# Two stages of an attention stack put into one block of programs, with projections moved across the seam between layers

**Profile.** The page is one execution under the profiler, slowest core; times in us unless marked ns, Lnnn a source line. Parts: engine busy times, 40 slices in busy tenths (PEclk is TensorE's granted clock), DMA queues, the critical chain, the costliest instruction groups (busy, mean ns, idle before and its releaser), DMA issues. The chain is left out here.

```text
span 333.4 us, 6610 instructions; the slowest of 8 cores (330.1 to 333.4 us)
## 1 busy us (share of the span) xinstructions
PE 292.1 (88%) x2304; PEld 258.3 (77%) x2304; DVE 211.4 (63%) x576; ACT 197.7 (59%) x532; POOL 152.6 (46%) x204
## 2 busy tenths in 40 slices
PE   5899998689899999987889999999879796988766
PEld 5677776458899999985879999999768674765455
DVE  0489998546788877864378877878540143878320
ACT  8589998244766766665256766666443251687342
POOL 7355952327657788782169577663600202000000
PEclk9979999969999999999599999999999999999969
DMA  4799345052547655563055566991300001500000
GB/s 136 175 337 332 128 147 205 0 161 94 201 147 222 208 188 161 204 220 128 1 188 144 196 205 174 262 328 70 129 1 2 0 0 39 214 0 2 0 3 16
DMA packets 10514, 44.75 MB, mean 134 GB/s; under 512 B 1137, under 2 KB 2161, under 8 KB 9202
## 3 DMA queue, kind: packets, MB, share of 16 engines
q1 hardware_dynamic: 7890, 30.17, 27.5%
q0 software_dynamic: 2448, 13.63, 12.9%
q10 hardware_dynamic: 144, 0.52, 0.6%
HBM read 44.19 MB, written 0.13 MB: 133 GB/s over the span
## 5 line engine op out<-in xcount | busy, mean ns | idle before, releaser
L1635 ACT ACTIVATE wide_psS<-wide_psS,wide_nmax 128x257 f32<-128x257 f32 x64 | 28.4, 444 | 44.8 <-DVE wide_nmax L1691 44.8
L1353 POOL TENSOR_TENSOR wide_qkv<-wide_qkv_full,wide_qkv 128x768 fp32r<-128x768 f32 x22 | 40.1, 1844 | 2.0 <-DMA wide_qkv<-in_qkv 1.8
L1458 POOL TENSOR_TENSOR wide_v<-wide_v_full,wide_v 128x512 fp32r<-128x512 f32 x16 | 20.6, 1288 | 27.4 <-ACT wide_v L1629 27.4
L939 ACT ACTIVATE gqa_Sm<-gqa_Sm,gqa_nmax 128x256 f32<-128x256 f32 x64 | 31.9, 502 | 2.0 <-DVE gqa_nmax L1054 1.7
L1674 DVE SCALAR_TENSOR_TENSOR wide_qk<-wide_psQ,first_a,wide_qk 128x512 fp32r<-128x512 f32 x32 | 23.9, 746 | 11.1 <-ACT wide_qk L1622 11.1
L1569 PE MATMUL wide_psC<-wide_PT,wide_v 128*128 128x256 f32 x192 | 30.4, 294 | 0.0
L1546 PE MATMUL wide_psS<-wide_qk 128*128 128x258 f32 x192 | 29.4, 286 | 0.5 <-DVE wide_Pr L1701 0.5
L1622 ACT ACTIVATE wide_qk<-wide_psQ,first_a 128x512 fp32r<-128x512 f32 x32 | 22.0, 689 | 12.0 <-PE wide_psQ L1509 11.7
L1701 DVE TENSOR_SCALAR wide_Pr<-wide_psS,wide_rec 128x256 f32<-128x256 f32 x64 | 28.0, 480 | 1.1
L1580 PE MATMUL wide_psO<-wide_wo,wide_ctxT 128*128 128x256 f32 x192 | 25.9, 282 | 0.8 <-DVE wide_ctxT L1712 0.8
L1546 PEld LDWEIGHTS wide_psS<-wide_qk 128*128 128x128 f32 x192 | 25.7, 191 | 1.1 <-DVE wide_Pr L1701 0.9
(11 more groups left out here) (254 smaller groups left out, 760.3 us busy)
## 6 DMA issues: line engine op xcount, KB each, us to landing
wide_qkv_full<-in_qkv SPq DMA_DIRECT2D x16, 768.0 KB, 4.5
wide_qkv<-in_qkv POOLq DMA_DIRECT2D x11, 768.0 KB, 5.0
wide_wo_full<-in_wo SPq DMA_DIRECT2D x16, 256.0 KB, 3.8
wide_qkv_last<-in_qkv POOLq DMA_DIRECT2D x5, 768.0 KB, 4.7
value_rows<-in_bv SPq DMA_DIRECT2D x2, 1024.0 KB, 11.1
learned_value_rows<-in_bias_v SPq DMA_DIRECT2D x2, 1024.0 KB, 14.8
mlp_w<-in_w_fc SPq DMA_DIRECT2D x2, 1024.0 KB, 12.7
mlp_w<-in_mlp_w SPq DMA_DIRECT2D x2, 1024.0 KB, 7.7
```

The lines of the kernel that those rows point to most:

```text
L939: nc.scalar.activation(Sm[:, m % SM, at], Sm[:, m % SM, at], ACT.Exp, bias=nmax[:, m % SM, x:x + 1], scale=-1.0, accum_out=sums[:, m // (2 ...
L1353: pool.tensor_tensor(self.qkv[g % self.QKV_RING][:, 1, piece], self.qkv_full[:, g % 2, piece], self.qkv[g % self.QKV_RING][:, 0, piece].bi ...
L1635: nc.scalar.activation(psS[:, n % RING, 0:KS], psS[:, n % RING, 0:KS], ACT.Exp, bias=nmax[:, n % 4:n % 4 + 1], accum_out=sums[:, h % 2, qt ...
```

**Starting point.**

| | before |
|---|---|
| median of 3 runs | 334.04 us (333.17 to 334.12) |
| the profiled execution, its own time | 335.16 us |
| its span on the slowest core | 333.4 us (cores: 330.1 to 333.4 us) |
| mean granted TensorE clock, by core | 0.963 to 0.969 |
| TensorE matmuls (PE), busy | 292.1 us, 88% of the span, 2304 instructions |
| TensorE weight loads (PEld), busy | 258.3 us, 77% |
| VectorE (DVE), busy | 211.4 us, 63% |
| ScalarE (ACT), busy | 197.7 us, 59% |
| GpSimd (POOL), busy | 152.6 us, 46% |

**Reference program.**

```python
# grouped attention: 32 query heads of 8 features, 8 key heads
q, k, v = x @ Wq + bq, ctx @ Wk + bk, ctx @ Wv + bv
x = layer_norm(softmax(q k^T / sqrt(8) + mask) v @ Wo + bo + x) * gamma + beta
...
# wide layers i = 1, 2: D = 256, H = 16 heads of K = 128 features
h = layer_norm(x, ln_scale, ln_offset)
qh = (h @ wq + bq).reshape(b, q_len, H, K)
kh = (ctx @ wk + bk).reshape(b, t, H, K)      # the context, the same in both layers
vh = (ctx @ wv + bv).reshape(b, t, H, K)
kh = concatenate([kh, bias_k]); vh = concatenate([vh, bias_v])     # one learned key and value
weights = softmax(einsum('bqhk,bthk->bhqt', qh, kh) / sqrt(K))
ctx_out = einsum('bhqt,bthk->bqhk', weights, vh).reshape(b, q_len, H * K)
x = x + ctx_out @ wo + bo
...
# then an MLP, an attention of one head, one of 16 small heads, and a last MLP
```

**Change tried.**

1. The grouped attention and both wide layers become one block; each engine runs the program of the first and then that of the wide layers, with no meeting of engines between. PSUM banks and one SBUF tile are shared by hand. GpSimd prepares the learned keys of both layers at the start.
2. Keys and values, which need the context alone, are made in the drains of the stage before. After the grouped attention's output: keys of heads 0 and 1 and values of pair 0, and after the norm's transposes keys of head 2. At the end of the first wide layer: keys of heads 0, 1 and 2 and values of pairs 0 and 1 of the second.
3. The queries of heads 0 and 1 are made together, in two banks (psQ and psO), first with the products that need only the high part of the normalised x, then the rest; then the queries of head 2; then the first scores. The row of the output's bias is added with the first output.
4. ScalarE writes the high part of the norm's result itself, straight from PSUM, and VectorE makes only the low part.
5. Inside a turn, the probabilities of head i-1 are turned ahead of the projection of head i+2, on TensorE, ScalarE and VectorE alike; ScalarE takes the context before it copies output weights.

```diff
-        if self.parts is not None:
-            for c in range(KC):
-                dve.wait_ge(self.hT_ready, c + 1)
-                link(nc.vector.tensor_copy(self.parts[0][:, c, :], self.hT[:, c, :]))
-                nc.vector.tensor_tensor(self.parts[1][:, c, :], self.hT[:, c, :], self.parts[0][:, c, :].bitcast(F32),
-                                        ALU.subtract).then_inc(self.parts_ready, 1)
+    def low_parts(self, dve):
+        for c in range(KC):
+            dve.wait_ge(self.hT_ready, c + 1)
+            self.nc.vector.tensor_tensor(self.parts[1][:, c, :], self.hT[:, c, :], self.parts[0][:, c, :].bitcast(F32),
+                                         ALU.subtract).then_inc(self.parts_ready, 1)
...
+        if self.parts is not None:
+            for c in range(KC):
+                act.wait_ge(self.transposed, c + 1)
+                scaled(self.parts[0][:, c, :], c).then_inc(self.high_ready, 1)
         for c in range(KC):
             act.wait_ge(self.transposed, c + 1)
...
+            scaled(self.hT[:, c, :], c).then_inc(self.hT_ready, 1)
...
+    def values_at(self, layer, i):
+
+        if i == 0:
+            return [1] if layer == 0 else []
+        if layer == 0 and i == self.H - 1:
+            return [self.PAIRS]
+        return [self.PAIRS * layer + (i + 1) // 2] if i % 2 == 1 and 3 <= i < self.H - 1 else []
+
+    def keys_at(self, layer, i):
+
+        h = {self.H - 2: self.H, self.H: self.H + 2}.get(i)
+        return [h] if layer == 0 and h else []
...
+        def bank_free(job):
+            if job >= 2:
+                pe.wait_ge(s.qk_lo, job - 1)
...
+        def queries(h0):
+            last = self.together(h0)[-1]
+            bank_free(self.job("q", last))
+            pe.wait_ge(self.normed[h0 // H].high_ready, KC)
+            for half, h in enumerate(self.together(h0)):
+                project(h, 0, self.place("q", half), h_parts, LOW_LAST[0:2])
+            pe.wait_ge(self.normed[h0 // H].parts_ready, KC)
+            for half, h in enumerate(self.together(h0)):
+                ins = project(h, 0, self.place("q", half), h_parts, LOW_LAST[2:])
+            ins.then_inc(s.qk_done, 1)
...
-            if first is not None:
-                pe.wait_ge(first.ready, 1)
-            pe.wait_ge(w.qkv_split, 2 * (p0 + 1))
-            keys(0)
-            pe.wait_ge(bo_in, 32)
-
-            nc.tensor.matmul(psO[:, :], ones, bo_row.unsqueeze(1).broadcast_to([1, NT, D]), start=True, stop=False)
-            normed.tensor(pe)
-
-            values(0, range(NT // 2))
-            queries(0)
-            values(0, range(NT // 2, NT))
-            queries_and_keys(1)
+        pe.wait_ge(self.context_parts.ready, 1)
+        keys(0)
+        values(0)
+        for layer in range(2):
+            h0 = H * layer
+            self.normed[layer].tensor(pe)
+            if layer == 0:
+                keys(2)
+            queries(h0)
+            queries(h0 + 2)
             for i in range(H + 2):
                 if i < H:
-                    score(i)
-                for p in values_at(i)[:i == 0]:
-                    values(p)
-                if i + 2 < H:
-                    queries_and_keys(i + 2)
+                    score(h0 + i)
+                if i == 0:
+                    for g in self.values_at(layer, i):
+                        values(g)
                 if 1 <= i <= H:
-                    turn(i - 1)
+                    turn(h0 + i - 1)
+                if 3 <= i + 2 < H:
+                    queries_and_keys(h0 + i + 2)
+                for h in self.keys_at(layer, i):
+                    keys(h)
                 if i >= 2:
-                    context(i - 2)
-                for p in values_at(i)[i == 0:]:
-                    values(p)
-                for p in output_at(i):
-                    output(p)
+                    context(h0 + i - 2)
+                if i > 0:
+                    for g in self.values_at(layer, i):
+                        values(g)
+                for p in self.output_at(i):
+                    output(PAIRS * layer + p)
+            if layer == 0:
+                values(PAIRS + 1)
...
+            @block.tensor
+            def _(pe):
+                grouped.tensor(pe)
+                wide.tensor(pe)
```

More of the change, by code:

```diff
@@ L7 @@
 from contextlib import ExitStack
+from dataclasses import dataclass
+from typing import Any, Callable
 import concourse.bass as bass
@@ L36 @@
 TERMS = [(0, 0), (0, 1), (1, 0)]
+LOW_LAST = [(0, 0), (1, 0), (0, 1)]
 class Core:
@@ L639, in gpsimd, with gqa_attention @@
                                      ).then_inc(self.ready, 1)
-def gqa_attention(k, X, xT, cT, wq, wk, wv, g_wo, bq, bk, mask, rows, ident, expand, loaded, load, load_act, context,
-                  prepare_more, between):
+@dataclass
+class Programs:
+    tensor: Callable
+    scalar: Callable
+    vector: Callable
+    gpsimd: Callable
+    scored: Any
+    finished: Any
+def gqa_attention(k, banks, shared, X, xT, cT, wq, wk, wv, g_wo, bq, bk, mask, rows, ident, expand, loaded, load_act,
+                  context, prepare_more, between):
     nc = k.nc
@@ L1164, in gqa_attention, with tensor, make, score @@
-    k.pop()
+    def tensor(pe):
+        def make(job):
+            kind, i, out, _, _ = job
+            before = [x for x in JOBS[:JOBS.index(job)] if x[2] is out]
+            if before:
+                pe.wait_ge(*freed_by(before[-1]))
+            if job in JOBS[0:2]:
+                wait_loaded(pe, kind)
+            if kind == "k":
+                for d in range(KC):
+                    ins = nc.tensor.matmul(out[:, 0:S], wk[:, d, :], cT[:, d, :], start=(d == 0),
+                                           stop=(d == KC - 1))
+            if kind == "q":
+                if i == 0:
+                    pe.wait_ge(prepared, 3)
+                for d in range(KC):
+                    ins = nc.tensor.matmul(out[:, 0:S], wq[:, d, i * P:(i + 1) * P], xT[:, d, :], start=(d == 0),
+                                           stop=(d == KC - 1))
+            if kind == "v":
+                for t in range(NT):
+                    for d in range(KC):
+                        ins = nc.tensor.matmul(out[:, t * G_VALUES:(t + 1) * G_VALUES],
+                                               cT[:, d, t * P:(t + 1) * P], wv[:, d, :], start=(d == 0),
+                                               stop=(d == KC - 1))
+            if kind == "ks":
+                pe.wait_ge(*freed_by(named("k", 0)))
+                if i == 0:
+                    pe.wait_ge(prepared, 2)
+                for x in range(2):
+                    ins = nc.tensor.matmul(out[:, x * S:(x + 1) * S], sel[:, 2 * G + 2 * i + x, :], kparts[:, :],
+                                           start=True, stop=True)
+            if kind == "qs":
+                c, g = 2 * i // G, 2 * i % G
+                pe.wait_ge(*freed_by(named("q", c)))
+                for x in range(2):
+                    for part in range(2):
+                        ins = nc.tensor.matmul(out[:, x * S:(x + 1) * S], sel[:, part * G + g + x, :],
+                                               qparts[:, c, part, :], start=(part == 0), stop=(part == 1))
+            ins.then_inc(job_done, 1)
+        def score(m):
+            (c, qt, j), half = place(m // 2), m % 2
+            if m >= RING:
+                pe.wait_ge(maxed, 2 * (m - RING + 1))
+            if m == 2:
+                pe.wait_ge(*freed_by(named("qs", 1)))
+            if qt == 0:
+                i = 2 * c + half
+                for kind in ("ks", "qs"):
+                    pe.wait_ge(*freed_by(named(kind, i)))
+                if (c, j) != (0, 0):
+                    pe.wait_ge(padded, 2 * (j - 1 + J * c) + half + 1)
+            for x in range(2):
+                g = G * c + 2 * half + x
+                ins = nc.tensor.matmul(psS[:, m % RING, x * S:(x + 1) * S], Qz[:, j, g, qt * P:(qt + 1) * P],
+                                       Kst[:, g, :], start=True, stop=True)
+            ins.then_inc(scored, 1)
+        def turn(m):
+            if m < RING:
+                last = [x for x in JOBS if x[2] is (T0, T1, T2)[m]][-1]
+                pe.wait_ge(*freed_by(last))
+            else:
+                pe.wait_ge(*copies(m - RING))
+            pe.wait_ge(exped, 2 * m + 2)
+            for x in range(4):
+                ins = nc.tensor.transpose(psT[:, m % RING, x * P:(x + 1) * P], Sm[:, m % SM, x * P:(x + 1) * P],
+                                          ident)
+            ins.then_inc(turned, 1)
+        def context_of(n):
+            c, qt, j = place(n)
+            u = n // J
+            pe.wait_ge(*copies(2 * n))
+            pe.wait_ge(*copies(2 * n + 1))
+            if n == 0:
+                pe.wait_ge(*freed_by(named("v", 0)))
+                pe.wait_ge(*freed_by(named("ks", 0)))
+            if j == 0 and u == 1:
+                pe.wait_ge(*freed_by(named("qs", 3)))
+            if j == 0 and u >= 2:
```

(216 more changed lines are left out.)

1157 lines of the change are left out of this document (479 added, 678 removed).

**Predicted.** TensorE was taken to bound the wide layers, leaving gains only at the two seams: 2.7 us at the first plus 1.5 us net at the second, 4.2 us off 334.0 us, giving 329.8 us, 80% between 325.5 and 334.0.

**Outcome.** The kernel now needs 1.8% more time.

The changed kernel takes 339.8 us (median of 4 runs, 338.92 to 340.63); the kernel before takes 333.92 us beside it (333.17 to 334.12). The ratio is 1.018, with a 95% interval of 1.0146 to 1.0214: 5.9 us slower. Times are medians of all executions of a kernel, which can hold one in which the cores of a die ran at a lower clock throughout; ratios and their intervals leave such executions out.

A forecast was written before the change was run, and what follows sets the result against it.

The forecast's parts named there:

- TensorE bounds the middle of the wide layers, and the new order inside a turn gives nothing there: Middle of the first wide layer: TensorE busy 10.00 of 10 us with 85 matmuls, so reordering a turn gains nothing.
- Matmuls moved into the empty stretch after the grouped attention cost nothing, and the first scores come 1.7 us earlier: First seam: 24 matmuls (2.8 us) fill the empty stretch at 64 us; first scores, at 76.58 us before, come 1.7 us earlier.
- Projections made ahead save about 1 us in the first turns of each layer: First turns of each wide layer: about 1 us saved, in the first layer because head 2 is already projected.
- 30 matmuls moved ahead of the last output bring the update of x 2 us later: End of first wide layer: 30 matmuls take 3.5 us, drain idle time absorbs about 1.5 us, x comes 2 us later.
- The stretch from the update of x to the next first scores shrinks to 9.5 us: Second seam: from update of x at 153.20 us to next scores at 165.17 us, 12 us shrinks to about 9.5 us.
- The stages behind are as before: Unchanged code behind the second wide layer: the prediction gives it no term, only the two seams change the time.
- The strongest way to the other side: the clock falls later, so that some 7 us at half clock lie in the turns, time near 337 us: Turns behind both seams: half clock costs 3.5 us at each, time near 337 us; slower by over 0.3% given 0.13.

**Why the prediction was wrong.**

The main cause of the 5.9 us is the clock of TensorE in stages that the change does not touch. The prediction put nothing for them. A wait of VectorE for its own last addition to x, new in the merged block, lengthens TensorE's pause at the meeting of all engines ahead of the next block from 1.03 to 1.28 us. Behind the longer pause the granted clock falls from 1.00 to 0.50 on 6 of 8 cores, on 5 of them again some 25 us later, and the unchanged rest takes 94.8 us in place of 90.7 us. With that wait alone taken away the ratio to the kernel before fell from 1.018 to 1.0088 and the rest took 90.6 us; with that wait alone put into the kernel before, that kernel became slower by a factor of 1.0094, 337.8 us against 334.4 us. The wait is thus worth some 3 of the 5.9 us.

The other 2.9 us lie ahead of that meeting or on single cores. The matmuls moved to the end of the first wide layer bring its update of x 2.15 us later, and the gains that should have paid for them came only in part. The clock has a share in this: with unused matmuls in TensorE's pauses at both seams (the openings of the two wide layers), and the wait away, the changed kernel takes 0.9967 times the kernel before. The kernel before was never run with its own pauses filled, so how much of that share the change brought stays open.

The Trainium skill, "TensorE: Matmul & The Clock Gate", Part 1, says that a TensorE without enough to do falls back to 1.2 GHz, half of 2.4 GHz, and that the same kernel meets the switch at different places from run to run. The traces agree with the first, since the low stretches are at 0.50. The runs agree with the second: core 0 of the changed kernel had a mean clock of 0.964, 0.949, 0.954 and 0.944 in its four executions. In this case a pause longer by 0.25 us decided whether any core fell there.

Step by step, as the prediction had it:

- *TensorE bounds the middle of the wide layers, and the new order inside a turn gives nothing there.* Right. The middle stays at 84 to 88 matmuls in 10 us, and the new order alone left a layer within 0.4 us (76.63 to 76.42 us, 76.79 to 76.42 us).
- *Matmuls moved into the empty stretch after the grouped attention cost nothing, and the first scores come 1.7 us earlier.* The first half was right, the second wrong: they came 0.5 us later (75.77 to 76.27 us, medians). Two terms were left out. The keys of head 2 were put ahead of the queries in the same bank, so the queries wait for their two drains, 1.43 us on core 3, and the queries and the scores then run at half clock. Core 3 of the changed kernel:

```profile
67.68 0.71 PE L1571 MATMUL banks<-cT_high,wide_qkv 128*128 128x256 f32 x4 [0.33 <-DVE shared L1788]
68.22 0.40 PE L1571 MATMUL banks<-cT_low,wide_qkv 128*128 128x256 f32 x2
70.05 2.08 PE L1571 MATMUL banks<-wide_hT_high,wide_qkv 128*128 128x256 f32 x8 [1.43 <-DVE shared L1788]
71.92 1.05 PE L1571 MATMUL banks<-shared,wide_qkv 128*128 128x256 f32 x4
74.82 1.22 PE L1571 MATMUL banks<-wide_hT_high,wide_qkv 128*128 128x256 f32 x4 [1.84 <-DVE shared L1788]
75.84 0.63 PE L1571 MATMUL banks<-shared,wide_qkv 128*128 128x256 f32 x2
76.26 1.49 PE L1628 MATMUL banks<-shared 128*128 128x258 f32 x6
```

  With unused matmuls in the pauses, core 3 has the same queries in 1.21 and 0.64 us:

```profile
70.55 1.21 PE L1571 MATMUL banks<-wide_hT_high,wide_qkv 128*128 128x256 f32 x8 [0.38 <-DVE shared L1795]
71.60 0.64 PE L1571 MATMUL banks<-shared,wide_qkv 128*128 128x256 f32 x4
...
74.90 0.87 PE L1628 MATMUL banks<-shared 128*128 128x258 f32 x6
```

  and the median of the first scores is 74.32 us, 1.45 us ahead of before. That is near the forecast, but it compares a seam at full clock with one that was in part at half clock. The queries of head 2 as well, made ahead of the first scores, wait 1.84 us for the drains of the queries of heads 0 and 1.
- *Projections made ahead save about 1 us in the first turns of each layer.* Right as a mechanism, but the clock and a term that was left out took it back. In the second layer the time from the first scores to the update of x went from 76.79 to 77.08 us in the median. Two cores, with the clock at half for only 1.8 to 1.9 us behind the first scores, took 75.7 us, 1.1 us less than before; three cores with 6.8 to 6.9 us of it took 77.2 us. Cores 6 and 3 of the changed kernel, TensorE from 165 to 172 us:

```profile
165.00:172.00 7.00, 5.23 (x30) 0.74 0.75 225
165.00:172.00 7.00, 5.64 (x28) 0.53 0.55 178
```

  In the first layer core 3 starts the scores of the fifth head 15.69 us behind the first scores in place of 16.80 us, and those of the sixth 21.59 us in place of 21.52 us. In between now stands the bias row, which the prediction had only taken out of the seam:

```profile
95.31 1.12 PE L1660 MATMUL banks<-wide_bo,consts 1*128 1x512 f32 x2
```

  A third cause of spread was there before the change: late in the second layer TensorE waits on some cores for weights that GpSimd splits, up to 1.12 us before. With the pauses at the seams filled it is up to 1.32 us, on a core whose clock stays at 1.00 and which takes 77.02 us for the layer:

```profile
218.77 0.74 PE L1571 MATMUL banks<-cT_high,wide_qkv 128*128 128x256 f32 x4 [1.32 <-POOL wide_qkv L1377]
```

- *30 matmuls moved ahead of the last output bring the update of x 2 us later.* Right in size: from the first scores to the update of x it takes 78.77 us in place of 76.63 us, and 78.73 us with the pauses at the seams filled. As the first turns gave nothing in sum, nothing was set against it.
- *The stretch from the update of x to the next first scores shrinks to 9.5 us.* The mechanism was right and the size off: 11.40 to 10.32 us in the median, and 9.44 us with the pauses filled. The difference between the last two is again the clock. The 12 us that the prediction started from are those of the slowest core.
- *The stages behind are as before.* This was never said, only assumed, and it is the largest miss: +4.04 us in the median.
- *The strongest way to the other side: the clock falls later, so that some 7 us at half clock lie in the turns, time near 337 us.* Its mechanism is in the traces. At the start of the second layer the clock is at half for 1.8 to 6.9 us behind the first scores, where it was at most 0.3 us, and in the first layer for up to 4.5 us, where it was none. With VectorE's last wait taken away the kernel takes 337.3 us, near the 337 us given for this way. What it did not name is the fall that cost most, in stages where nothing had been changed. Its chance of 13% was far too small for a kernel that already spent some 3.5% of its clock behind pauses.

What stays open: why the second drop, near 270 us, comes after the change on 5 of the 6 cores that had the first drop and on one that had not, but on none of the 5 that had the first drop when the seams were filled. The code there is the same, with pauses of 1.10, 0.61 and 0.61 us in all of them. It also comes without the first drop, on 1 or 2 of 8 cores, in every kernel in which the first is missing. That it went from 6 cores to 1 with VectorE's last wait taken away ties it to that wait; how the one leads to the other is not shown.

**What to carry to other kernels.**

When TensorE's granted clock falls behind pauses, the price of a pause is not its length. Read every pause of TensorE that the change makes longer, at the entry of the next block too, and price the unchanged code behind it at the lower clock; with many cores, one that falls sets the time. An engine's wait for its own last write, right before all engines meet, is worth looking for, and a few unused matmuls in a pause are a cheap test of whether the clock is what one pays for, best made on both kernels.

**What was not expected of the hardware.**

- A wait of VectorE for its own instruction ahead of a meeting of engines delayed the start of the next block by 0.25 us (0.55 us from the end of the addition, where it was 0.30 us; in the merged block and in the kernel before with the wait put in).
- Between pauses of 1.06 us and 1.28 us of TensorE at the same place lay the difference between 0 of 40 and 14 of 24 cores whose clock fell.
- Work whose result nobody reads, 36 matmuls of 128x256 in TensorE's pauses at the first seam, made the first scores of the first wide layer come 1.95 us sooner (76.27 to 74.32 us).
